# Giving the experts' matrix products 16-bit float parts with scales made on the chip, and moving the blank fills

## The chip, the core and the metric

The kernel runs on one core of a Trainium2 chip. The metric is the device time of one execution in microseconds (us), from start to end. Three runs of the kernel before gave 1024.3, 1025.4 and 1026.23 us; the median is 1025.4 us. The engines are named as in the profile: PE is the matrix engine (PEld its weight loads), DVE the vector engine, ACT the scalar engine, POOL the general engine, SP the queue that issues most loads.

## What is computed

The input is one image of 256 channels and 96x96 points (9216 tokens). A first layer normalises it over channels, makes from a low-frequency filter a factor per token, and adds a gated value projection. A second layer is a mixture of 8 experts: each token goes to the expert of its largest gate logit, up to a capacity, and the expert is a two-layer network with float32 weights. Cut to what this case touches:

```python
x = x + conv_ref(ln_c(x), ...)            # filter, query maximum, value
t = to_tokens(x)                          # 9216 x 256
logits = ln_t(t) @ gate_w + gate_b        # 8 experts
idx, prb = argmax(softmax(logits)), its probability
buf[e, pos] = ln_t(t)                     # tokens sorted to experts, capacity 1440
hmid = relu(einsum('ecd,edf->ecf', buf, w1) + b1)   # 256 -> 1024
ybuf = einsum('ecf,efd->ecd', hmid, w2) + b2        # 1024 -> 256
y = nan_to_num(ybuf[idx, pos] * prb * kept)
out = from_tokens(t + y)
```

## The kernel before

Each engine has a program of its own, written by hand; they meet only at semaphores. The tokens are taken in 18 chunks of 512 (`NCH`), and a helper (`pipeline`, or `unrolled`, which writes every turn out) gives each engine a list of stages with lags: at turn s it does stage (lag, f) on chunk s - lag. The parts in order of time:

1. Load and normalise (to about 109 us). SP loads a chunk of x (`load_x`, two buffers, each load waits for the transposes of the chunk before last), PE turns it to tokens (L1058), ACT keeps it (L494), DVE takes statistics (L677, L683), ACT normalises it (L511), PE turns it back (L1066), ACT keeps it (L498), DVE takes the largest and smallest magnitudes (L718, L722). Beside that POOL issues eight fills of `slot_rows` with a blank row (L430), one after every second chunk turned.
2. Quantise and project on the filter's waves (to 149 us). Here POOL issues six blank fills of `token_y` (L434). PE starts it once all chunks are kept and the table `basis_f`, loaded behind x on SP's queue, is there.
3. Waves back, root, query product and its maximum (to 240 us): float16 products at L1122, ACT squares (L548), POOL adds (L441), ACT roots (L554), DVE splits the root in two 32-bit parts (L817, L819), PE multiplies (L1130), DVE takes maxima (L824).
4. Value, second normalisation, routing (to about 393 us). PE: value (L1179), turn (L1066), logits (L1171), counts (L1153, L1154); DVE: gate and residual (L851, L858), statistics, routing, placing (L921 to L940); POOL scatters the rows to `slot_rows` (L450). The first expert's weights are loaded and split here.
5. The experts (402.5 to 957.7 us). 24 steps of 480 rows (`STEP`), three steps to an expert (`EXPERT_STEPS`). In a step f runs over the 8 blocks of 128 hidden units. The numbers are split in a high and a low part, and a product is the three products high x high, high x low, low x high. PE does `up` of block f (L1216, six matmuls of 480 columns), then `down` of the block three before (L1233, six more). ACT evicts the hidden block twice, to the rounded high part (L606) and to full precision (L607, `h32`); DVE subtracts for the low part (L981). `down` waits for that, and `up` for the eviction of two blocks before. After block f = 2 PE finishes the last step (`down` of block 7, then a wait for its own result and the count `step_done`, L1236 to L1238), turns the next step's rows (L1200), does `up` of block 3, and then `down` of block 0, which waits until both halves of the last result have been read out of their banks: ACT `keep_y0` (L613) and DVE `keep_y1` (L987). PE turns the result (L1249) at blocks 4 and 6, ACT scales it (L624), DVE guards it in five operations (L998 to L1006) at blocks 5 and 7, POOL scatters it (L461). Between these, at slots of (step of the expert, f) written out in tables, ACT rounds the next expert's weights in eight pieces of 512 columns (`W_SLOTS`, L577) and DVE subtracts for their low parts (`LO_SLOTS`, L951). There is one raw buffer, `w_raw`, for both weights in turn.
6. Load the results per chunk, add, turn, store (957.7 to the end at 1023.8 us).

The parts of the experts are of type float32r (4 bytes, rounded to what the array takes).

Of the kernel before, what the change touches and what calls it, by code (L numbers as in the profile page):

```python
# [31 lines left out]
P = 128  # L32
KC = C // P
NT = HW // P
CT = 4
# [22 lines left out]
FMAX = 3.4028234663852886e38  # L58

# [46 lines left out]
def program(nc, x, wT, b_qv, gate_w, gate_b, w1, w2, b12T, fwd, inv, out):  # L106
    ctx = ExitStack()
    with ctx:
# [16 lines left out]
        spare = sb("spare", [P, 2], F32)  # L125

# [144 lines left out]
        w2_loaded = sem("w2_loaded")  # L271
        w_hi = sem("w_hi")
# [8 lines left out]
        step_done = sem("step_done")  # L281
# [21 lines left out]
        W_SLOTS = [(0, f) for f in (4, 5, 6, 7)] + [(2, f) for f in (0, 1, 2, 3)]  # L303
        LO_SLOTS = [(0, 5), (0, 6), (0, 7), (1, 0)] + [(2, 1), (2, 2), (2, 4), (2, 4)]
# [15 lines left out]
        def _(sp):  # L320
# [16 lines left out]
            def load_w1(e):  # L337
                if past(e, 1):
                    hold(sp, w_lo, e * (2 * W_PARTS), held)
                sp.dma_start(w_raw[:, :].rearrange("p (u f) -> p u f", u=KC),  # L340
                             w1[bass.ds(e, 1), :, :].rearrange("e (u p) f -> p (e u) f", p=P)).then_inc(w1_loaded, 16)

            def load_w2(e):
                hold(sp, w_lo, e * (2 * W_PARTS) + W_PARTS, held)
                sp.dma_start(w_raw[:, :].rearrange("p (u c) -> p u c", u=KF),
# [4 lines left out]
            load_w1(0)  # L350
            load_w2(0)
# [48 lines left out]
        def _(pool):  # L400
# [26 lines left out]
            pool.wait_ge(made, MADE)  # L427
            for q in range(ROWS // P // BLANK):
                pool.wait_ge(x_turned, 2 * q + 2)
                pool.dma_start(slot_rows.rearrange("(p r) c -> p r c", p=P)[:, q * BLANK:(q + 1) * BLANK, :],  # L430
                               blank[:, :, :].broadcast_to([P, BLANK, ROW])).then_inc(blanks, 16)
            for q in range(NT // BLANK):
                pool.wait_ge(scaled, 3 * q + 1)
                pool.dma_start(token_y.rearrange("(p r) c -> p r c", p=P)[:, q * BLANK:(q + 1) * BLANK, :],  # L434
                               blank[:, :, 0:C].broadcast_to([P, BLANK, C])).then_inc(blanks, 16)
# [7 lines left out]
            pipeline(pool, NCH, 2, [(0, power)])  # L443
# [37 lines left out]
        def _(act):  # L481
# [87 lines left out]
            def round_w(e, b, n):  # L569

                if n == 0 and past(e, 2):
                    hold(act, step_done, (e - 1) * EXPERT_STEPS, held)
                if n % W_PARTS == 0:
                    hold(act, (w1_loaded, w2_loaded)[n // W_PARTS], e * 16 + 16, held)
                hl = (w1_hl, w2_hl)[n // W_PARTS][b][:, :, :, :].rearrange("p a u c -> p a (u c)")
                part = slice(n % W_PARTS * W_PART, (n % W_PARTS + 1) * W_PART)
                act.activation(hl[:, 0, part], w_raw[:, part], ACT.Copy).then_inc(w_hi, 1)  # L577

            def first_w1(k, m, over):

                if isinstance(k, int) and NCH - 3 <= k < NCH - 1:
                    for n in range(W_PARTS // 2):
                        round_w(0, 0, (k - (NCH - 3)) * (W_PARTS // 2) + n)
# [4 lines left out]
            pipeline(act, NCH, 6, [(3, u_normalised), (3, keep_u), (3, first_w1), (2, x1_deviation)])  # L588

            def x_rounded(s, m):  # L590
# [3 lines left out]
                act.activation(x_hl[m % 2][:, 0, :, :], banks[:, 5:7, 0:STEP], ACT.Copy).then_inc(xe_hi, 1)  # L594
                act.activation(ex[:, :, :], rows[m % 3][:, :, C:NO], ACT.Exp).then_inc(exp_done, 1)

            def hidden(s, m, f, i):
# [6 lines left out]
                bias = b1s[:, bass.ds((i * 2 + m // EXPERT_STEPS) * KF + f, 1)]  # L604
                part = banks[:, (m * KF + f) % 3, 0:STEP]
                act.activation(h_hl[f % 4][:, 0, :], part, ACT.Relu, bias=bias)  # L606
                act.activation(h32[f % 2][:, :], part, ACT.Relu, bias=bias).then_inc(h_ready, 1)  # L607

            def keep_y0(s, m, i):
                hold(act, step_done, s + 1, held)  # L610
# [750 lines left out]
```

## Time and profile before

| | |
|---|---|
| median of three runs | 1025.4 us |
| profiled execution, its time | 1025.56 us |
| its span, first to last instruction | 1023.8 us |
| PE busy | 892.1 us (87%) |
| PE weight loads busy | 766.3 us (75%) |
| DVE busy | 651.5 us (64%) |
| ACT busy | 583.6 us (57%) |
| POOL busy | 236.6 us (23%) |
| mean granted clock of PE | 0.917 |

The span is 1.8 us shorter than the time of the same execution, since the time has what lies around the instructions. Busy times count compute only. In rows of a group of instructions "x6" is their number and the time goes from the first start to the last end; in square brackets is how long the engine had been idle and what ended that. The granted clock is 1.00 at 2.4 GHz and 0.50 at 1.2 GHz.

### The profile page before, as it was taken

Reading aid. Unit: us, or ns where it says so; the run is one execution under the profiler, and the core shown is the slowest. Engines: PE = TensorE matmul, PEld = TensorE weight load, DVE = VectorE, ACT = ScalarE, POOL = GpSimd, SP = SyncE. Lnnn points to the kernel's source line nnn. Section 1 sums busy time; section 2 is a strip of 40 time slices with the busy share of each in tenths; the row PEclk is TensorE's granted clock in tenths of the full one; section 3 lists DMA queues with packets and bytes.
Section 4 is the critical chain, followed back from the end, with each engine's and each line's share of the span. In section 5 each row is a group of like instructions: output and inputs, shape, how many; then the busy total and the mean of one; then the engine's idle time right before and its main releaser. Section 6 shows DMA issues by size and latency. Waiting matters only on the chain.

```text
span 1023.8 us, 16078 instructions
## 1 busy us (share of the span) xinstructions
PE 892.1 (87%) x4924; PEld 766.3 (75%) x4924; DVE 651.5 (64%) x1441; ACT 583.6 (57%) x962; POOL 236.6 (23%) x222
## 2 busy tenths in 40 slices
PE   4655568999999977999999999999999999999455
PEld 3544555988988966888888888888888888888344
DVE  5788786998878862455665566555655665554553
ACT  5777766662444452665666556656665666555233
POOL 2010115550455561011121121111112122111300
PEclk7666697999999967999999999999999999999776
DMA  8998370000221215302320331223123305000099
GB/s 236 243 251 240 125 245 24 23 15 1 96 76 70 69 58 148 82 20 74 82 86 8 91 88 51 73 81 81 34 66 105 86 20 130 5 1 20 12 376 350
DMA packets 58536, 100.88 MB, mean 99 GB/s; under 512 B 6422, under 2 KB 37194, under 8 KB 58344
## 3 DMA queue, kind: packets, MB, share of 16 engines
q1 hardware_dynamic: 38936, 50.91, 17.7%
q0 software_dynamic: 13664, 38.93, 13.4%
q10 hardware_dynamic: 5872, 10.29, 2.6%
q8 instruction: 27, 0.44, 0.2%
q14 instruction: 37, 0.30, 0.1%
HBM read 51.76 MB, written 53.47 MB: 103 GB/s over the span
## 4 chain that ended last, share of the span: by engine, by line
PE 70%; DMA 13%; DVE 6%; issue 5%; ACT 4%; POOL 2%; ACTq 0%; DVEq 0%; POOLq 0%; SPq 0%; PEldq 0%
PE banks L1216 25%; PE banks L1233 25%; DMA work<-in_x 6%; PE banks L1179 3%; PE banks L1058 3%; DMA out_dram<-planar 3%; PE banks L1130 3%; PE banks L1066 3%; PE banks L1200 2%; DMA slot_rows<-ut,slot 2%; PE banks L1249 2%; DVE hi L817 2%; PE banks L1171 2%; POOL slot_rows L450 1%; ACT ut L511 1%
## 5 line engine op out<-in xcount | busy, mean ns | idle before, releaser
L1216 PE MATMUL banks<-x_hl,w_hl 128*128 128x480 f32 x1152 | 288.9, 386 | 0.1
L1233 PE MATMUL banks<-h_hl,w_hl 128*128 128x480 f32 x1152 | 282.2, 380 | 0.0
L981 DVE TENSOR_TENSOR h_hl<-h,h_hl 128x480 fp32r<-128x480 f32 x192 | 125.7, 655 | 218.2 <-ACT h L607 217.8
L1233 PEld LDWEIGHTS banks<-h_hl,w_hl 128*128 128x128 f32 x1152 | 216.3, 188 | 34.9
L606 ACT ACTIVATE h_hl<-banks,b12s 128x480 fp32r<-128x480 f32 x192 | 127.1, 662 | 196.4 <-PE banks L1216 192.7
L1216 PEld LDWEIGHTS banks<-x_hl,w_hl 128*128 128x128 f32 x1152 | 211.0, 188 | 32.4 <-ACT h L607 0.5
L461 POOL DMA_INDIRECT token_y<-y_rows,number x96 | 101.6, 1058 | 475.8 <-DVE y_rows L1006 440.6
L607 ACT ACTIVATE h<-banks,b12s 128x480 f32<-128x480 f32 x192 | 125.4, 653 | 0.0
L450 POOL DMA_INDIRECT slot_rows<-ut,slot x72 | 74.4, 1033 | 85.5 <-DVE slot L940 69.1
L1058 PE MATMUL banks<-ident,work 128*128 128x128 f32 x288 | 51.5, 337 | 39.1 <-DMA work<-in_x 26.2
L1058 PEld LDWEIGHTS banks<-ident,work 128*128 128x128 f32 x288 | 42.5, 177 | 45.2 <-issue 38.3
L1179 PE MATMUL banks<-wv,fc 128*128 128x256 f32 x288 | 73.4, 383 | 0.0
L1130 PE MATMUL banks<-wq_hl,hi 128*128 128x256 f32 x288 | 58.3, 294 | 1.7 <-DVE lo L819 1.7
L511 ACT ACTIVATE ut<-xt,shift,rstd 128x256 f32 (+1 forms) x72 | 37.4, 590 | 38.0 <-DMA slot_rows<-ut,slot 32.1
L677 DVE BATCH_NORM_STATS2 bn<-xt 128x6 f32<-128x256 f32 (+1 forms) x144 | 54.9, 417 | 4.7 <-issue 4.5
L441 POOL TENSOR_TENSOR work<-work,ut 128x1024 f32<-128x1024 f32 x18 | 43.1, 2396 | 45.6 <-DVE lo L819 31.1
L1066 PE MATMUL banks<-ident,total 128*128 128x128 f32 x144 | 27.9, 364 | 29.0 <-DVE total L1044 27.3
L1179 PEld LDWEIGHTS banks<-wv,fc 128*128 128x128 f32 x288 | 49.3, 190 | 4.7
L1066 PE MATMUL banks<-ident,work 128*128 128x128 f32 x144 | 32.5, 401 | 21.5 <-ACT work L511 21.3
L624 ACT ACTIVATE y_rows<-banks,prob 120x256 f32<-120x256 f32 x96 | 40.3, 471 | 18.9 <-PE banks L1249 12.9
L1130 PEld LDWEIGHTS banks<-wq_hl,hi 128*128 128x128 f32 x288 | 45.7, 192 | 5.9 <-issue 2.6
L1066 PEld LDWEIGHTS banks<-ident,total 128*128 128x128 f32 x144 | 23.3, 191 | 33.5 <-DVE total L1044 16.4
(136 smaller groups left out, 1319.5 us busy)
## 6 DMA issues: line engine op xcount, KB each, us to landing
w_raw<-in_w SPq DMA_DIRECT2D x16, 1024.0 KB, 6.1
slot_rows<-ut POOLq DMA_DIRECT2D x8, 1590.0 KB, 14.7
rows<-slot_rows SPq DMA_DIRECT2D x24, 496.9 KB, 8.2
work<-in_x SPq DMA_DIRECT2D x18, 512.0 KB, 7.9
token_y<-ut POOLq DMA_DIRECT2D x6, 1536.0 KB, 6.9
y_in<-token_y SPq DMA_DIRECT2D x18, 512.0 KB, 11.8
out_dram<-planar ACTq DMA_DIRECT2D x18, 512.0 KB, 6.4
ut<-in_inv SPq DMA_DIRECT2D x18, 96.0 KB, 1.9
```

Of the source, the lines that this page charges most:

```text
L450: pool.indirect_dma_start(out=slot_rows[:, :], out_offset=bass.IndirectOffsetOnAxis(slot[m % 3][:, j:j + 1], 0), in_=ut[:, m % 3 * CT + j, ...
L461: pool.indirect_dma_start(out=token_y[:, :], out_offset=bass.IndirectOffsetOnAxis(number[m % PAIR][:, j:j + 1], 0), in_=y_rows[m % 2][:, j ...
L606: act.activation(h_hl[f % 4][:, 0, :], part, ACT.Relu, bias=bias)
L607: act.activation(h32[f % 2][:, :], part, ACT.Relu, bias=bias).then_inc(h_ready, 1)
L677: dve.bn_stats(bn6[:, j, :], xt[:, bass.ds(k * CT + j, 1), :].rearrange("p j c -> p (j c)")).then_inc(done, 1)
L981: dve.tensor_tensor(part[:, 1, :], h32[f % 2][:, :], part[:, 0, :], ALU.subtract).then_inc(h_lo, 1)
L1058: last = pe.transpose(tokens_of(bank)[:, j, u * P:(u + 1) * P], src[:, u, j * P:(j + 1) * P], ident[:, :])
L1066: last = pe.transpose(banks[:, bank + u, j * P:(j + 1) * P], src(j)[:, u * P:(u + 1) * P], ident[:, :])
L1130: pe.matmul(out_tile, a[:, u, :], w[:, b, u, :], start=n == 0, stop=False)
L1179: pe.matmul(o, fc[:, u, bass.ds(k * CHUNK + j * P, P)], wv[:, u, :], start=u == 0, stop=False)
L1216: last = pe.matmul(o, w1_hl[b][:, wp, u, f * P:(f + 1) * P], x_hl[m % 2][:, xp, u, :], start=n == 0, stop=n == 5)
L1233: last = pe.matmul(banks[:, 3 + u, 0:STEP], w2_hl[b][:, wp, f, u * P:(u + 1) * P], part[:, hp, :], start=f == 0 and wp + hp == 0, stop=f = ...
```

## The change

The experts' parts become float16. Since float16 holds only numbers up to some 65,000, every operand gets a scale, made from a bound that the chip computes:

- Rows: times the constant 2048, both in ACT's rounding and in DVE's subtraction.
- Weights: DVE takes the largest magnitude of each of the eight pieces (`peak_w`, at slots `PEAK_SLOTS`), PE sums the peaks over partitions with a matrix of ones (`bound`, 4 columns, at `BOUND_SLOTS`), and DVE makes from it the scales, in eleven small operations per expert (`units_w1`, `units_h`, `units_w2`, at `UNIT_SLOTS`). Rounding and subtraction of the weights take the scale as a per-partition operand.
- Hidden block: both evictions take a scale operand beside the bias operand, and the bias is a scaled copy. The result's evictions take a scale operand too.

With that go other edits:

- `w_raw` is two buffers. The rounding and subtraction of weights move by one step of the expert, and the load of both weights moves ahead.
- `step_done` and PE's wait on its own last result are gone; the evictions of the result wait on `down_done` itself.
- The eight fills of `slot_rows` all wait until 16 of the 18 chunks of x have been turned, and then follow at once. The six fills of `token_y` go from part 2 into part 3, one after every second of POOL's additions.
- The stage lists of POOL in part 3, and of ACT and DVE in part 4, are written out turn by turn.
- The first expert's peaks, bounds and scales are made in part 4, one peak per chunk.

```diff
+X_GAIN = 2048.0
-        w_raw = sb("w_raw", [P, KC * FF], F32, two)
+        w_raw = [sb(f"w_raw{b}", [P, KC * FF], F32, two) for b in range(2)]
-            w1_hl.append(sb(f"w1_hl{b}", [P, 2, KC, FF], F32R, two))
-            w2_hl.append(sb(f"w2_hl{b}", [P, 2, KF, C], F32R, two))
+            w1_hl.append(sb(f"w1_hl{b}", [P, 2, KC, FF], F16, two))
+            w2_hl.append(sb(f"w2_hl{b}", [P, 2, KF, C], F16, two))
-        x_hl = [sb(f"x_hl{b}", [P, 2, KC, STEP], F32R, two) for b in range(2)]
+        x_hl = [sb(f"x_hl{b}", [P, 2, KC, STEP], F16, two) for b in range(2)]
-        h_hl = [sb(f"h_hl{b}", [P, 2, STEP], F32R, two) for b in range(4)]
+        h_hl = [sb(f"h_hl{b}", [P, 2, STEP], F16, two) for b in range(4)]
...
-        W_SLOTS = [(0, f) for f in (4, 5, 6, 7)] + [(2, f) for f in (0, 1, 2, 3)]
-        LO_SLOTS = [(0, 5), (0, 6), (0, 7), (1, 0)] + [(2, 1), (2, 2), (2, 4), (2, 4)]
+        PEAK_SLOTS = [(0, 0), (0, 1), (0, 2), (0, 4)] + [(0, 6), (1, 0), (1, 1), (1, 2)]
+        BOUND_SLOTS = [(0, 6), (1, 4)]
+        UNIT_SLOTS = [(0, 7), (1, 1), (1, 5)]
+        W_SLOTS = [(1, f) for f in (4, 5, 6, 7)] + [(2, f) for f in (0, 1, 2, 3)]
+        LO_SLOTS = [(1, 5), (1, 6), (1, 7), (2, 0)] + [(2, 1), (2, 2), (2, 4), (2, 4)]
...
             pool.wait_ge(made, MADE)
+            pool.wait_ge(x_turned, NCH - 2)
             for q in range(ROWS // P // BLANK):
-                pool.wait_ge(x_turned, 2 * q + 2)
                 pool.dma_start(slot_rows.rearrange("(p r) c -> p r c", p=P)[:, q * BLANK:(q + 1) * BLANK, :],
                                blank[:, :, :].broadcast_to([P, BLANK, ROW])).then_inc(blanks, 16)
-            for q in range(NT // BLANK):
-                pool.wait_ge(scaled, 3 * q + 1)
...
+            unrolled(NCH, 2, [(0, power), (0, blank_tokens)])
...
-                act.activation(h_hl[f % 4][:, 0, :], part, ACT.Relu, bias=bias)
-                act.activation(h32[f % 2][:, :], part, ACT.Relu, bias=bias).then_inc(h_ready, 1)
+                act.activation(h_hl[f % 4][:, 0, :], part, ACT.Relu, bias=bias, scale=unit)
+                act.activation(h32[f % 2][:, :], part, ACT.Relu, bias=bias, scale=unit).then_inc(h_ready, 1)
...
+            def peak_w(e, b, n):
+                if n % W_PARTS == 0:
+                    hold(dve, (w1_loaded, w2_loaded)[n // W_PARTS], e * 16 + 16, held)
+                part = slice(n % W_PARTS * W_PART, (n % W_PARTS + 1) * W_PART)
+                dve.tensor_reduce(peaks[:, n // W_PARTS, n % W_PARTS:n % W_PARTS + 1], w_raw[n // W_PARTS][:, part], AXX,
+                                  ALU.max, apply_absolute_value=True).then_inc(w_peaks, 1)
...
+            def bound(e, n):
+                hold(pe, w_peaks, e * (2 * W_PARTS) + (n + 1) * W_PARTS, held)
+                pe.matmul(banks[:, 6, 496 + 4 * n:500 + 4 * n], ones1[:, :], peaks[:, n, :], start=True, stop=True
+                          ).then_inc(bounded, 1)
...
                 last.then_inc(down_done, 1)
-                if f == KF - 1:
-                    pe.wait_ge(down_done, g + 1)
-                    pe.sem_inc(step_done, 1)
```

## Rows read from the trace of the kernel before

**Rows 1.** Busy time of each engine in stretches of the run.

```profile
core 0: us, PE busy (x) PEld busy (x) DVE busy (x) ACT busy (x) POOL busy (x), PEclk, DMA share, GB/s
17.40:83.60 66.20, 38.50 (x187) 33.44 (x185) 51.34 (x145) 50.22 (x86) 6.15 (x6) 0.65 1.03 249
...
240.00:366.00 126.00, 119.98 (x805) 109.16 (x804) 100.03 (x422) 54.27 (x100) 57.71 (x56) 1.00 0.19 66
...
402.50:957.70 555.20, 547.79 (x2675) 466.42 (x2673) 320.80 (x593) 335.93 (x601) 95.57 (x90) 1.00 0.23 60
```

**Rows 2.** Timeline of PE in the experts: start us, us, operation, count.

```profile
415.25 1.47 PE L1216 MATMUL banks<-x_hl,w_hl 128*128 128x480 f32 x6
...
423.11 1.47 PE L1216 MATMUL banks<-x_hl,w_hl 128*128 128x480 f32 x6
```

**Rows 3.** Timeline around the turn of a step, after block 2.

```profile
427.04 1.48 PE L1233 MATMUL banks<-h_hl,w_hl 128*128 128x480 f32 x6
...
428.82 1.01 PE L1200 MATMUL banks<-ident,rows 120*128 120x120 f32 x8 [0.30 <-PE banks L1233]
...
430.99 0.82 PE L1233 MATMUL banks<-h_hl,w_hl 128*128 128x480 f32 x3
```

**Rows 4.** Matmuls of three kinds by line: duration ns least/median/most.

```profile
L1233 PE MATMUL banks<-h_hl,w_hl x1152: 377/381/384, 408.7 to 957.3; 128*128 128x480 f32 x192
...
L1122 PE MATMUL banks<-ut,waves x72: 377/379/634, 152.8 to 224.6; 96*128 96x512 f16 x72
...
L1257 PE MATMUL banks<-ident x72: 272/273/421, 385.6 to 402.5; 128*128 128x256 bf16 x72
```

**Rows 5.** The turn one step later, with a weight piece at block 2.

```profile
451.00 0.65 ACT L607 ACTIVATE h<-banks,b12s 128x480 f32<-128x480 f32 x1
...
452.01 1.01 PE L1200 MATMUL banks<-ident,rows 120*128 120x120 f32 x8 [0.30 <-PE banks L1233]
...
452.86 0.71 DVE L987 TENSOR_SCALAR y<-banks,b12s 128x480 f32<-128x480 f32 x1
...
454.18 1.03 PE L1233 MATMUL banks<-h_hl,w_hl 128*128 128x480 f32 x4
```

**Rows 6.** ACT on 512 columns, with two per-partition operands and with none.

```profile
L540 ACT ACTIVATE work<-work,qs x18: 797/798/812, 112.3 to 144.5; 128x512 f32<-128x512 f32 x18
...
L577 ACT ACTIVATE w_hl<-w_raw x64: 613/630/635, 363.8 to 873.6; 128x512 fp32r<-128x512 f32 x64
```

**Rows 7.** By line: DVE's reduction and conversion, PE's small matmul of the logits.

```profile
L718 DVE TENSOR_REDUCE most<-fc x18: 1202/1206/1223, 17.4 to 108.7; - x12, 128x2 f32<-128x1024 f32 x6
...
L1171 PE MATMUL banks<-gate_col,work x288: 256/256/362, 254.9 to 382.2; 128*128 128x8 f32 x144
...
L769 DVE TENSOR_SCALAR qT<-banks x18: 1217/1224/1225, 115.2 to 147.1; 128x1024 bf16<-128x1024 f32 x18
```

**Rows 8.** Timeline of DVE: a small operation, and a guard of the result.

```profile
504.17 0.18 DVE L975 RECIPROCAL prob<-den 120x4 f32<-120x4 f32 x1
...
508.29 0.42 DVE L998 TENSOR_SCALAR y_bad<-y_rows 120x512 int32<-120x512 f32 x1
...
510.90 0.65 DVE L981 TENSOR_TENSOR h_hl<-h,h_hl 128x480 fp32r<-128x480 f32 x1
```

**Rows 9.** The fills: count, KB each, us to landing; their issues by line.

```profile
slot_rows<-ut POOLq DMA_DIRECT2D x8, 1590.0 KB, 14.7
...
L430 POOL DMA_DIRECT2D slot_rows<-ut x8: 1018/1018/1253, 10.8 to 85.3; - x8
```

**Rows 10.** The chain that ended last, in the first part: start us, us, what.

```profile
72.38 11.47 DMA work<-in_x
...
98.47 2.07 ACT work L511 x4
...
103.51 2.07 ACT work L511 x4
```

**Rows 11.** Timeline of POOL in the waves' part.

```profile
176.81 2.39 POOL L441 TENSOR_TENSOR work<-work,ut 128x1024 f32<-128x1024 f32 x1 [1.99 <-DVE lo L819]
```

More of the change, by code:

```diff
@@ L58 @@
 FMAX = 3.4028234663852886e38
+X_GAIN = 2048.0
+TOP = 32000.0
+TINY = 1e-30
+NORM = 256.0
 def hold(eng, semaphore, n, held):
@@ L125, in program @@
         spare = sb("spare", [P, 2], F32)
+        peaks = sb("peaks", [P, 2, 4], F32)
+        b1_peak = sb("b1_peak", [P, E], F32)
+        b1_unit = sb("b1_unit", [P, E], F32)
+        units = [sb(f"units{b}", [P, 8], F32) for b in range(2)]
+        b1_here = [sb(f"b1_here{b}", [P, KF], F32) for b in range(2)]
         one = ExitStack()
@@ L441, in power, with blank_tokens @@
                 pool.tensor_tensor(work[2 + m][:, :], work[m][:, :], im_sq[m][:, :], ALU.add).then_inc(power_ready, 1)
-            pipeline(pool, NCH, 2, [(0, power)])
+            def blank_tokens(k, m, over):
+                if k % 2 == 1 and k // 2 < NT // BLANK:
+                    q = k // 2
+                    pool.dma_start(token_y.rearrange("(p r) c -> p r c", p=P)[:, q * BLANK:(q + 1) * BLANK, :],
+                                   blank[:, :, 0:C].broadcast_to([P, BLANK, C])).then_inc(blanks, 16)
+            unrolled(NCH, 2, [(0, power), (0, blank_tokens)])
             pool.wait_ge(blanks, 16 * BLANKS)
@@ L1166, in gate_logits @@
                     pe.wait_ge(routed, (k - 1) * ROUTED + 2)
+                if k == NCH - 8:
+                    pe.wait_ge(b1_peaks, 1)
+                    pe.matmul(banks[:, 6, 480:488], ones1[:, :], b1_peak[:, :], start=True, stop=True)
+                    bound(0, 0)
+                if k == NCH - 4:
+                    bound(0, 1)
                 uT = work_uc[2 + m % 2]
@@ L1191, in _, with turn_rows @@
             unrolled(NCH, 6, [(1, value_first), (3, turn_u), (1, value_last), (4, count), (3, gate_logits)])
-            def turn_rows(s, m, loads):
+            def turn_rows(s, m, loads, units_read=None):
                 pe.wait_ge(rows_loaded[m % 3], loads)
@@ L1197, in turn_rows @@
                     pe.wait_ge(xe_lo, s)
+                if units_read is not None:
+                    pe.wait_ge(unit_steps, units_read)
                 for u in range(KC):
@@ L1271, in pair @@
                             down(i * PAIR + dm, dm, df, i)
+                        if not (last and m >= EXPERT_STEPS) and (m % EXPERT_STEPS, f) in BOUND_SLOTS:
+                            pe.wait_ge(xe_lo, i * PAIR + m + 2)
+                            bound(i * 2 + m // EXPERT_STEPS + 1, BOUND_SLOTS.index((m % EXPERT_STEPS, f)))
                         if f in (4, 6) and not (first and m == 0):
@@ L1274, in pair @@
                         if f == 2 and not (last and m == PAIR - 1):
-                            turn_rows(i * PAIR + (m + 1), m + 1, i * 32 + ((m + 1) // 3 + 1) * 16)
+                            e = i * 2 + m // EXPERT_STEPS + 1
+                            turn_rows(i * PAIR + (m + 1), m + 1, i * 32 + ((m + 1) // 3 + 1) * 16,
+                                      (None, e * UNITS + 1, e * UNITS + 8)[0 if last and m >= EXPERT_STEPS
+                                                                        else m % EXPERT_STEPS])
                 if last:
```

138 lines of the change are left out of this document (108 added, 30 removed).

## The prediction

> **What bounds the kernel now.** I read the busy times by stretch first. In the experts' stretch PE is busy 547.8 of 555.2 us at a granted clock of 1.00, DVE 320.8 and ACT 335.9 [rows 1]: PE bounds it, and 54% of the time lies there. The value and routing part is PE's too (120.0 of 126.0 us). The first part is nobody's: PE 38.5, DVE 51.3 and ACT 50.2 of 66.2 us, with the DMA engines full at 249 GB/s [rows 1]. Then the timeline of PE in the experts: six matmuls every (423.11 - 415.25) / 6 = 1.31 us, 218 ns each, with nothing between them [rows 2]. Last the turn of a step, where PE does stop: its last matmul starts at 427.04 + 5 x 0.218 = 428.13, the next could start 0.22 later at 428.35, and starts at 428.82 after the wait on PE itself [rows 3].
>
> **Matmuls.** A matmul's record is its spacing and a constant tail. The 32-bit matmul of 480 columns has a median of 381 ns; a float16 one of 512 columns 379, a bfloat16 one of 256 columns 273 [rows 4]. Between the last two the slope is 106 / 256 = 0.414 ns a column, so a 16-bit matmul of 480 columns comes to 366 ns, 15.3 less. 2 x 1152 matmuls x 15.3 ns = 35.3 us off PE's path. The bound on the other side is that nothing comes off (rival C). The Trainium skill, "TensorE: Matmul & The Clock Gate", section "Weight-path perf modes — Fast Weight Load (FWL) and DoubleRow", has a rule against this change: the array takes one element per cell per cycle whatever the element's width, so a narrower type alone speeds nothing up. By that the term would be 0. The rows disagree, 381 against 366, and I go by them.
>
> **PE's wait on itself.** 428.82 - 428.35 = 0.47 us, at 23 turns of a step: 10.8 us off PE [rows 3].
>
> **What is late next there.** `down` of block 0 waits for `keep_y1`, which stands on DVE behind the subtraction of block 2 and whatever piece sits at block 2. Before, one step in three had a piece there; now all three have (peaks at (0, 2) and (1, 2), a subtraction at (2, 2)). I count from S, the start of the step's last matmul, S = 452.01 - 0.68 = 451.33 in [rows 5]. There ACT ends the second eviction of block 2 at 451.65, S + 0.32; DVE ends `keep_y1` at 453.57, S + 2.24; PE begins `down` 0 at 454.18, S + 2.85. So 0.61 us of slack. After: the next matmul after S comes at S + 0.20 instead of S + 0.68, and what lies between (2.17 us from the turn to `down` 0) shrinks by six times 15 ns, so PE wants it at S + 2.28. ACT starts 0.08 nearer to S, since the six matmuls ahead of S are 0.09 shorter. Its two evictions now have a second per-partition operand. 512 columns take 798 ns with two such operands and 630 with none [rows 6], 84 ns an operand, so the pair ends at S + 0.32 + 0.08 + 0.17 = S + 0.57. DVE's chain is 453.57 - 451.65 = 1.92 us from there; with 0.04 to wake PE that is S + 2.53. PE waits 0.25 us. At 23 turns: +5.8 us. A peak of 512 columns I take like the subtraction it stands for (a reduction of 1024 takes 1206 [rows 7], near 0.66 for half with the fixed part). If the operand were free the wait would be 0.08, or +1.8 us; if DVE comes late by 0.4 more, +15 us. The Trainium skill, "ScalarE: Activation LUTs", section "What ACT_TABLE_LOAD costs", gives 93 ns for each pointer operand where the rows give 84; by that the term is 6.2.
>
> **New work on PE.** Two `bound` matmuls per expert for seven experts inside the stretch, 4 columns, 32-bit. The nearest row is the 8-column matmul of the logits, two records for each matmul (288 for 144), 256 ns long [rows 7]. Less the tail that the longer records have over their spacing (381 - 218 = 163 ns) each stands for some 0.1 us. Two of them and a little for a weight load that can't hide behind four columns: 0.25 us, 14 x 0.25 = +3.5 us (2 to 7).
>
> **New work on ACT and DVE.** ACT has 336 / 24 = 14.0 us of work in a step of 23.1; 8 x 0.17 and some 0.4 for the other operands make 15.8 of about 21.4. DVE has 13.4; a third of eight peaks (0.65) and eleven small operations (0.18 and a little between them [rows 8]) makes 15.8. Both fit on average. Where they crowd: DVE at step 1, blocks 5 to 7. Block 5 has the subtraction 0.66, units 0.7, a weight piece 0.69 and the guard, 2.6 from first to last [rows 8]: 4.7 against a block time of 2.44; block 6 has 1.35; block 7 has 4.0. DVE is then up to 2.9 us late. `down` runs three blocks behind `up`, 7.3 us, of which eviction and subtraction take 2.4, and ACT's own wait for DVE comes two blocks behind; so some 4 us of lateness pass unseen. I set +2 us for it (0 to 16).
>
> **The blank fills of the first part.** 8 x 1590 KB [rows 9] no longer run beside x. With no wait for x the chain of ACT, PE and ACT passes a chunk in 103.51 - 98.47 = 5.04 us [rows 10]; in the mean it took (108.7 - 17.4) / 17 = 5.37 [rows 7]. 17 x 0.33 = 5.6; a fuller PE may see a better clock than 0.65, so -6 us (-9 to -2). The fills now follow 23 us before the part's end, with the last chunk of x and `basis_f` beside them; in the trace the last fill is issued at the same point, 85.3 us [rows 9], and both came in time, so I charge nothing (the bad case is rival D). The second part needs nothing from DMA. In the third, POOL's issue of a fill takes 1.02 us [rows 9]; it waits 1.99 us between two additions [rows 11], so nothing.
>
> **Value and routing.** Eight peaks of 0.65 us on DVE, one a chunk; DVE is idle 26 of 126 us there [rows 1], 1.4 a chunk, which covers them. The chunk with the first scales has 2.1 us more, and part of it delays the count; the second load of 1 MB runs beside the scatters. +2 us (0 to 5). The stage lists written out I take at nothing. The moved loads of later weights run where DMA moves 60 GB/s [rows 1].
>
> **The sum.** -6 + 2 - 35.3 - 10.8 + 5.8 + 3.5 + 2 = -38.8 us. From 1025.56 us, the time of the profiled execution (1.8 us over its span and within 0.2 of the runs' median): **986.8 us**, say 987.
>
> **Rivals.** A: ACT and DVE keep up at the turn of a step too, since DVE's lateness never meets PE and no stall is left: 987 - 8 = 979 us. For it: 0.25 us is small beside the estimates it is made from. B: the crowded blocks reach PE. If DVE is 2 us too late for PE once an expert, 8 x 2 = 16: 1003 us. For it: every slot table is fuller; against it: DVE has a quarter of each step free even after. C: the change does not do what its types say, and 16-bit operands stream no faster than 32-bit ones, so that the 15 ns belong to something else in the experts (their 480 columns, the accumulation): the first term is 0, the slack at the turn is larger (stall 1.4), so -6 + 2 - 10.8 + 3.5 + 1.4 = -9.9: 1016 us. Against it: the records of three kinds. D: the fills, 12.7 MB, at 248 GB/s last 51 us from about 81, and `basis_f` or the last chunk wait for their end at 132; the first part's work would end near 104: +28, 1015 us. For it: a fill takes 14.7 us to land [rows 9], and a chunk of x beside one took 11.47 [rows 10]. Against it: x got through at all while fills ran. E, the other side: DVE becomes the bound through its subtraction L981, which now mixes a 32-bit and a 16-bit input and writes 16 bits. To lose all of the gain a step must come to 21.3 + 38.8 / 24 = 22.9 us; DVE has 15.8, so each of the eight would have to take 0.66 + 0.89 = 1.55 us, and from there on each further 0.1 costs 19 us; at 1.65 the time is 1045 us. Against it: writing bfloat16 from 32 bits takes DVE 1224 ns for 1024 columns, like its 32-bit work [rows 7].
>
> **How the numbers follow.** The forecast 0.55, A 0.20, B 0.10, C 0.06, D 0.06, E 0.03. The forecast's own range, from its terms' ends that are not rivals, is 980 to 995. The range for 8 in 10 takes A whole and B in: 974 (A with the first part's full 9 us) to 1004. A measurement of this kernel tells 0.2%, 2 us, from no change. All cases but E lie far below 1023: faster 0.96; same 0.01, slower 0.03, from E.
>
> **What will show it.** Medians of L1216 and L1233 near 366 ns and six matmuls every 1.22 us; 381 means C. L606 and L607 near 740 ns. At the turn of a step no idle time behind L1233's own end, but PE waiting before `down` 0 for DVE's `y`, 0.25 us; none means A. Waits of PE for DVE at other blocks mean B. The last `most` (L718) starting at about 103 instead of 108.7 us; a long PE wait ahead of part 2 means D. L981 above 1 us means E. The forecast is wrong above all if the crowding of DVE is worse than I counted, since its waits for scales add up in order.

## The result, and the profile after

The changed kernel takes 984.6 us (median of 4 runs, 983.97 to 985.45), the kernel before 1024.9 (4 runs, 1022.25 to 1026.23) on the same chip. The ratio is 0.9618, with a 95% interval of 0.9601 to 0.9635: 40 us faster. (Ratios here and below are estimated from the single runs and can differ in the third decimal from the quotient of the two medians.) The profiled execution took 983.97 us with a span of 982.0. The forecast was 987, in a range of 974 to 1004. Executions fall in a fast and a slow state, and one of those below, of the kernel without the scale operand, was slow (1073.35 us at a mean granted clock of 0.798, the others 0.921 to 0.932) and is left out of its numbers.

The page of the changed kernel has these busy times in its part 1, and these groups in its part 5 (busy us, mean ns of one, idle time just before them and what ended it).

```profile
PE 853.2 (87%) x4958; PEld 566.7 (58%) x4958; DVE 699.7 (71%) x1595; ACT 623.8 (64%) x962; POOL 245.5 (25%) x222
...
L1340 PE MATMUL banks<-x_hl,w_hl 128*128 128x480 f16 x1152 | 264.5, 366 | 0.0
L1357 PE MATMUL banks<-h_hl,w_hl 128*128 128x480 f16 x1152 | 264.1, 366 | 11.6 <-DVE y L1091 11.6
L635 ACT ACTIVATE h_hl<-banks,b_here,units 128x480 f16<-128x480 f32 x192 | 144.1, 751 | 136.8 <-PE banks L1340 132.8
L636 ACT ACTIVATE h<-banks,b_here,units 128x480 f32<-128x480 f32 x192 | 142.7, 743 | 0.0
L1082 DVE TENSOR_TENSOR h_hl<-h,h_hl 128x480 f16<-128x480 f32 x192 | 125.7, 655 | 136.7 <-ACT h L636 133.1
```

The matmul takes 366 ns where it took 381 [rows 4], `h`'s two evictions about 90 ns more than before, the subtraction L1082 (L981 before) the same 655 ns though its types are now mixed. And `down` (L1357) waits 11.6 us for DVE's `keep_y1` (L1091): the page counts from a matmul's modelled end. Counted from the start of one matmul to the start of the next, with 0.20 us for the matmul itself, it is 15.0 us in 21 of the 23 turns.

Two stretches of the changed kernel, the first part from the first `most` to the last, and the experts (PE, PEld, DVE, ACT and POOL busy, granted clock, DMA share, GB/s):

```profile
17.60:98.30 80.70, 44.02 (x251) 38.19 (x249) 68.58 (x191) 67.44 (x117) 8.35 (x8) 0.74 0.57 156
393.70:916.90 523.20, 511.59 (x2701) 268.06 (x2699) 366.36 (x726) 375.95 (x601) 98.71 (x90) 1.00 0.23 63
```

Against [rows 1] the experts' stretch is 32 us shorter, DVE and ACT have more in it (366 and 376 us for 321 and 336), and PE still fills it: 511.6 of 523.2. In the first part DMA is no longer full.

Where the time went, by the starts of landmarks in the two traces:

| part | before | after | difference | forecast |
|---|---|---|---|---|
| start to the last `most` of part 1 | 108.69 | 98.27 | -10.4 | -6 |
| from there to the first `gate_value` | 135.89 | 135.98 | +0.1 | 0 |
| first `gate_value` to the experts' first `up` | 157.97 | 159.45 | +1.5 | +2 |
| experts, first `up` to last `down` | 554.76 | 522.86 | -31.9 | -34.8 |
| last `down` to the end | 66.44 | 65.36 | -1.1 | 0 |

The median lies 2.4 us under the forecast, and the two traces differ by 41.8 us where 38.8 were forecast. That it is so near is partly luck: the first part gave 4.4 us more, the experts 2.9 less, and the other three rows 1.5 more. The last of these is not the change's: in a second profile of the unaltered changed kernel the same stretch was 66.4 us again.

The turn of a step is where the experts fell short. Two turns from the timeline of the changed kernel, the first in a step that is written out (its last `down` matmul starts at 439.46), the second in one inside the loops over pairs of experts (548.33):

```profile
439.30 0.74 ACT L636 ACTIVATE h<-banks,b_here,units 128x480 f32<-128x480 f32 x1
...
440.07 0.66 DVE L1082 TENSOR_TENSOR h_hl<-h,h_hl 128x480 f16<-128x480 f32 x1 [0.63 <-ACT h L636]
440.48 1.38 PE L1340 MATMUL banks<-x_hl,w_hl 128*128 128x480 f16 x6
440.55 0.74 ACT L645 ACTIVATE y<-banks,b12s,units 128x480 f32<-128x480 f32 x1
440.65 0.74 DVE L1033 SCALAR_TENSOR_TENSOR w_hl<-w_raw,units,w_hl 128x512 f16<-128x512 f32 x1
441.31 0.77 DVE L1091 TENSOR_SCALAR y<-banks,units,b12s 128x480 f32<-128x480 f32 x1
...
442.23 0.97 PE L1357 MATMUL banks<-h_hl,w_hl 128*128 128x480 f16 x4 [0.37 <-DVE y L1091]
...
548.41 0.74 ACT L636 ACTIVATE h<-banks,b_here,units 128x480 f32<-128x480 f32 x1
...
549.58 0.66 DVE L1082 TENSOR_TENSOR h_hl<-h,h_hl 128x480 f16<-128x480 f32 x1 [0.23 <-issue]
550.15 0.68 DVE L980 TENSOR_REDUCE peaks<-w_raw 128x1 f32<-128x512 f32 x1
550.75 0.77 DVE L1091 TENSOR_SCALAR y<-banks,units,b12s 128x480 f32<-128x480 f32 x1
...
551.67 1.17 PE L1357 MATMUL banks<-h_hl,w_hl 128*128 128x480 f16 x5 [0.94 <-DVE y L1091]
```

With S the start of the last `down` matmul, as in the prediction, PE wants block 0 of `down` at S + 2.24 (in the first turn 440.48 + 6 x 0.203 = 441.70). In the first turn a weight piece (L1033) stands ahead of `keep_y1`, which ends at 441.31 + 0.77 = S + 2.62; PE starts at S + 2.77. In the second the eviction L636 starts at S + 0.08 instead of S - 0.16 and ends at 549.15; DVE, which has four small operations besides, begins the subtraction L1082 only 0.43 us after that, and PE starts at S + 3.34. The wait is 0.46 to 0.54 us in the eight turns with a piece outside the loops (3.9 us together) and 0.71 to 1.50 in the twelve inside (10.5). In the last expert, which has no pieces to make, there is none in two turns and 0.69 us in the last, where no rows are turned and PE comes to `down` 0 at S + 1.42, before `keep_y1` ends at S + 1.96.

### The profile page after: what moved, and what is told of

It is laid out like the page before. It is cut to its first block, busy times and chain, and to the rows that moved or that the text cites. A ratio compares the mean times of both kernels' runs of the same rounds, so it can differ in the third digit from the quotient of the medians.

```text
span 982.0 us, 16258 instructions
## 1 busy us (share of the span) xinstructions
PE 853.2 (87%) x4958; PEld 566.7 (58%) x4958; DVE 699.7 (71%) x1595; ACT 623.8 (64%) x962; POOL 245.5 (25%) x222
## 4 chain that ended last, share of the span: by engine, by line
PE 62%; DVE 11%; ACT 9%; issue 8%; DMA 6%; POOL 2%; ACTq 1%; SPq 1%; DVEq 0%; POOLq 0%
PE banks L1357 20%; PE banks L1340 20%; PE banks L1176 4%; PE banks L1301 4%; PE banks L1240 4%; DMA y_in<-token_y 3%; ACT work L532 3%; PE banks L1168 2%; PE banks L1370 2%; PE banks L1293 2%; DMA slot_rows<-ut,slot 2%; DVE y L1091 2%; DVE hi L849 1%; POOL slot_rows L471 1%; DVE peaks L980 1%
## 5 line engine op out<-in xcount | busy, mean ns | idle before, releaser
L1357 PE MATMUL banks<-h_hl,w_hl 128*128 128x480 f16 x1152 | 264.1, 366 | 11.6 <-DVE y L1091 11.6
L1340 PE MATMUL banks<-x_hl,w_hl 128*128 128x480 f16 x1152 | 264.5, 366 | 0.0
L635 ACT ACTIVATE h_hl<-banks,b_here,units 128x480 f16<-128x480 f32 x192 | 144.1, 751 | 136.8 <-PE banks L1340 132.8
L1082 DVE TENSOR_TENSOR h_hl<-h,h_hl 128x480 f16<-128x480 f32 x192 | 125.7, 655 | 136.7 <-ACT h L636 133.1
L1357 PEld LDWEIGHTS banks<-h_hl,w_hl 128*128 128x128 f16 x1152 | 111.2, 98 | 137.1 <-issue 19.8
L1340 PEld LDWEIGHTS banks<-x_hl,w_hl 128*128 128x128 f16 x1152 | 112.7, 98 | 106.7 <-issue 0.2
L636 ACT ACTIVATE h<-banks,b_here,units 128x480 f32<-128x480 f32 x192 | 142.7, 743 | 0.0
L1168 PE MATMUL banks<-ident,work 128*128 128x128 f32 x288 | 50.0, 331 | 22.0 <-DMA work<-in_x 8.0
L532 ACT ACTIVATE ut<-xt,shift,rstd 128x256 f32<-128x256 f32 x72 | 37.4, 590 | 36.1 <-DMA slot_rows<-ut,slot 32.1
L1176 PE MATMUL banks<-ident,work 128*128 128x128 f32 x144 | 27.0, 349 | 36.2 <-ACT work L532 36.2
L656 ACT ACTIVATE y_rows<-banks,prob 120x256 f32<-120x256 f32 x96 | 40.2, 471 | 10.8 <-PE banks L1370 8.6
L1033 DVE SCALAR_TENSOR_TENSOR w_hl<-w_raw,units,w_hl 128x512 f16<-128x512 f32 x64 | 46.7, 746 | 0.2
## 6 DMA issues: line engine op xcount, KB each, us to landing
slot_rows<-ut POOLq DMA_DIRECT2D x8, 1590.0 KB, 35.2
```

The costliest lines, as they stand in the source:

```text
L532: last = act.activation(tile(j), xt[:, bass.ds(k * CT + j, 1), :].rearrange("p j c -> p (j c)"), ACT.Identity, bias=shift[b][:, j:j + 1], ...
L636: act.activation(h32[f % 2][:, :], part, ACT.Relu, bias=bias, scale=unit).then_inc(h_ready, 1)
L1082: dve.tensor_tensor(part[:, 1, :], h32[f % 2][:, :], part[:, 0, :], ALU.subtract).then_inc(h_lo, 1)
L1168: last = pe.transpose(tokens_of(bank)[:, j, u * P:(u + 1) * P], src[:, u, j * P:(j + 1) * P], ident[:, :])
L1176: last = pe.transpose(banks[:, bank + u, j * P:(j + 1) * P], src(j)[:, u * P:(u + 1) * P], ident[:, :])
L1340: last = pe.matmul(o, w1_hl[b][:, wp, u, f * P:(f + 1) * P], x_hl[m % 2][:, xp, u, :], start=n == 0, stop=n == 5)
```

## The experiments

Theory 1: the experts' gain is the type's (15 ns a matmul) and the wait's that PE had on itself; it is given back in part at the turn of a step, where `keep_y1` stands on DVE behind a piece for the next expert. Its rivals: the type gives nothing and the stages around it do; or the give-back comes not from that piece but from the loops, whose waits stand against register values (theory 2), or from the slower evictions. For the first part: the fills took DMA from x, or only moved.

The runs were made on three chips; whether one of them is the chip of the first result is not known. There the kernel before takes 1031.8, 1030.8 and 1034.1 us, the changed one 985.3 on the last of them. So ratios are against the kernel before on the same chip, and comparisons between kernels go by their stretch of experts, which repeats: 522.86 and 522.84 us in two profiles of the changed kernel.

**The types alone.** The kernel before, with the experts' parts declared as float16 and nothing else changed: the scales and bounds of the changed kernel are not in it.

```diff
-            w1_hl.append(sb(f"w1_hl{b}", [P, 2, KC, FF], F32R, two))
-            w2_hl.append(sb(f"w2_hl{b}", [P, 2, KF, C], F32R, two))
+            w1_hl.append(sb(f"w1_hl{b}", [P, 2, KC, FF], F16, two))
+            w2_hl.append(sb(f"w2_hl{b}", [P, 2, KF, C], F16, two))
...
-        x_hl = [sb(f"x_hl{b}", [P, 2, KC, STEP], F32R, two) for b in range(2)]
+        x_hl = [sb(f"x_hl{b}", [P, 2, KC, STEP], F16, two) for b in range(2)]
...
-        h_hl = [sb(f"h_hl{b}", [P, 2, STEP], F32R, two) for b in range(4)]
+        h_hl = [sb(f"h_hl{b}", [P, 2, STEP], F16, two) for b in range(4)]
```

> The kernel before with only the four kinds of experts' parts (w1_hl, w2_hl, x_hl, h_hl) declared float16 instead of float32r: no scales, no peaks, no moved work. Theory 1, the type makes the matmul shorter: medians of L1216 and L1233 fall from 381 to 366 ns, 2304 x 15.3 ns = 35 us, and nothing takes it back, since PE's wait on itself still covers the result's evictions: 989 to 990 us. Theory 2, the shorter matmul of the changed kernel comes from something else: 1025 us. The scales are left out, so the low-order accuracy of the products differs from the reference.

994.4 us against 1031.8, ratio 0.9641 (0.9603 to 0.9678). The experts take 517.3 us, 37.5 less than before. The groups of instructions by line:

```profile
L1216 PE MATMUL banks<-x_hl,w_hl 128*128 128x480 f16 x1152 | 264.4, 366 | 0.1
L1233 PE MATMUL banks<-h_hl,w_hl 128*128 128x480 f16 x1152 | 264.2, 366 | 0.0
L606 ACT ACTIVATE h_hl<-banks,b12s 128x480 f16<-128x480 f32 x192 | 127.0, 662 | 166.1 <-PE banks L1216 151.2 <-DVE h_hl L981 10.6 <-issue 4.2
L981 DVE TENSOR_TENSOR h_hl<-h,h_hl 128x480 f16<-128x480 f32 x192 | 125.6, 655 | 184.0 <-ACT h L607 182.2
```

The type by itself gives the whole of it; the forecast's 35.3 was 2.2 short. By the starts, 2208 matmuls that another instruction follows without a gap are spaced 218.7 ns in the mean in the kernel before and 202.5 here, 35.7 us; and the passage from the last transpose to the second matmul behind it, in 69 places, takes 1.4 us less in all. (The 989 to 990 us expected were reckoned from the 1025 of the first runs.) The parts of weights and of data changed their type together, and a weight load went from 188 to 98 ns with the spacing; whether the loads or the streamed columns give the 16 ns no run tells. PE waits 0.1 us for `keep_y1` here, since its wait on itself is still there (11.2 us in 23 turns, as before) and no second operand slows the evictions. This kernel's experts are 5.6 us shorter than the changed kernel's: scales and bounds, with the wait on itself gone, cost that much net.

**The fills alone.** The kernel before, with the blank fills of the first part moved behind x and the later ones onto POOL's slots of the third part.

```diff
+            pool.wait_ge(x_turned, NCH - 2)
             for q in range(ROWS // P // BLANK):
-                pool.wait_ge(x_turned, 2 * q + 2)
...
-            for q in range(NT // BLANK):
-                pool.wait_ge(scaled, 3 * q + 1)
-                pool.dma_start(token_y.rearrange("(p r) c -> p r c", p=P)[:, q * BLANK:(q + 1) * BLANK, :],
...
-            pipeline(pool, NCH, 2, [(0, power)])
+            unrolled(NCH, 2, [(0, power), (0, blank_tokens)])
```

> The kernel before with only the blank fills moved (slot_rows after 16 chunks turned, token_y into POOL's additions of part 3). The changed kernel's last `most` starts at 98.3 instead of 108.7 us. Theory 1, the fills' move alone gives that, 10 us: 1015 us. Theory 2, it gives only the 6 us of the prediction and the rest is from other edits: 1019 us. In part 3 the moved fills cost at most 0.5 us.

1014.9 us against 1031.8, ratio 0.9847 (0.9811 to 0.9884). The experts are as before, 554.95 us. The last `most` starts at 98.9 us, in the types' kernel, where the fills are as before, at 115.0. One line of each, `fills_only` first, then the types' kernel:

```profile
L720 DVE TENSOR_REDUCE most<-fc x18: 1202/1204/1222, 17.2 to 98.9; - x12, 128x2 f32<-128x1024 f32 x6
```

```profile
L718 DVE TENSOR_REDUCE most<-fc x18: 1201/1203/1223, 17.5 to 115.0; - x12, 128x2 f32<-128x1024 f32 x6
```

All the gain of the first part is the fills', and its size is not a fixed one: with the fills beside x the last `most` came at 108.7 us in the first trace, and at 110.4 and 115.0 in two kernels on one chip whose first parts are the same, without them at 98.3 and 98.9. This would account for the times of the kernel before, medians of 1025 to 1034 us in four sets of runs, where the changed kernel takes 984.6 and 985.3 in two. It is not shown: no profile of the kernel before was taken beside the slower ones.

**The wait on itself alone.** The kernel before without it; ACT and DVE wait for `down_done` as in the changed kernel.

```diff
-                if f == KF - 1:
-                    pe.wait_ge(down_done, g + 1)
-                    pe.sem_inc(step_done, 1)
...
-                dve.wait_ge(step_done, s + 1)
+                dve.wait_ge(down_done, s * KF + KF)
```

> The kernel before with only PE's wait on its own last result and step_done taken out; the evictions wait on down_done. The wait cost 11.2 us at 22 turns. Theory 1, at two steps in three nothing stands behind block 2 on DVE and the gain is kept, at the third keep_y1 is late by up to 0.5 us: -11 + 3, 1016 to 1017 us. Theory 2, the eviction takes the wait's whole place at every step: 1025 us. Theory 3, all of it is gained: 1014 us.

1020.9 us against 1031.8, ratio 0.9906 (0.9877 to 0.9935); the experts 545.3, 9.5 less. Of the 11.2 us that this wait cost in the kernel before, 1.5 came back as waits for `keep_y1`: 0.28 at each of the four turns inside the loops that have a piece, 0.26 at the last turn, and 0.03 or less at the three outside that have one. So in the kernel before the two waits already lay over each other there, and the loops already cost.

**The wait put back into the changed kernel.**

```diff
+                if f == KF - 1:
+                    pe.wait_ge(down_done, g + 1)
+                    pe.sem_inc(step_done, 1)
...
-                dve.wait_ge(down_done, s * KF + KF)
+                dve.wait_ge(step_done, s + 1)
```

> The changed kernel with PE's wait on its own last result and step_done put back. In the changed kernel PE waits before down of block 0 for keep_y1, 15 us in 21 turns. Theory 1, both waits cover the same time, so the one put back only takes the other's place: 985 to 987 us. Theory 2, they add up: 984.6 + 11 = 996 us.

988.7 us, ratio 0.9591 (0.9556 to 0.9626); the experts 525.7, only 2.8 more than the changed kernel's. PE's waits in it, totals, times and the longest:

```profile
PE banks L1325 <- PE banks L1358: 6.4, 18, 0.5
...
PE banks L1358 <- DVE y L1092: 2.1, 6, 0.7
```

Counted by starts, 11.6 us go to the wait on itself in 22 turns and 4.0 to `keep_y1`, instead of none and 15.0; the rest of the 2.8 us stands mostly at `bound` matmuls (1.2) and at the transposes of rows (0.8). In the changed kernel the removal of this wait is worth 2.8 us, in the kernel before it was worth 9.5: the 11 us moved some 2 us on, from the turn to `down` 0. Theory 1 holds.

**`keep_y1` ahead of the piece.** DVE does the piece of block 2 one block later, behind `keep_y1`; `pieces` holds the three loops over slots as they were.

```diff
+                        if f == 3:
+                            pieces(i, m, 2, last)
                         rest_h(s, m, f)
-                        if not (last and m >= EXPERT_STEPS):
...
+                        if f != 2:
+                            pieces(i, m, f, last)
```

> The changed kernel with DVE's piece of block 2 (peaks at (0, 2) and (1, 2), weight subtraction at (2, 2)) put behind keep_y1 instead of ahead of it. Theory 1, that piece is what PE waits for before down of block 0 (15.0 us in 21 turns): the wait all but goes, the experts' stretch falls from 522.9 to 508 to 510 us, the ratio to the kernel before to 0.947 to 0.950. Theory 2, PE waits for something else in that place (the read-out of the bank itself, ACT): the ratio stays at 0.962.

974.9 us against 1030.8, ratio 0.9457 (0.9428 to 0.9486). The experts take 513.6 us, 9.3 less than the changed kernel's, where 13 to 15 were expected. PE's waits before `down` 0 by the page's count, in the changed kernel (L1357) and in this one (L1363), totals, times and the longest:

```profile
PE banks L1357 <- DVE y L1091: 11.6, 21, 1.3
```

```profile
PE banks L1363 <- DVE y L1091: 2.1, 4, 0.9
```

At the eight turns outside the loops that had a piece PE now starts `down` 0 at S + 2.24, with no wait; by starts 4.0 us are left, 3.3 in the twelve turns inside the loops and 0.7 in the last turn of all. Theory 1 holds for the larger part: the piece was 11 of the 15 us of waits. What it missed is what the loops add.

**The loops of ACT and DVE written out**, the piece left where it was.

```diff
-            with act.Fori(1, PAIRS - 1) as i:
+            for i in range(1, PAIRS - 1):
...
-            with dve.Fori(1, PAIRS - 1) as i:
+            for i in range(1, PAIRS - 1):
```

> The changed kernel with ACT's and DVE's loop over the two middle pairs of experts written out, so that their waits are on constants. In the 12 looped steps PE's wait at block 0 is 0.7 to 1.5 us, in the others 0.46 to 0.53. Theory 1, the register work of the looped waits makes that difference: the 12 steps fall to 0.5 us each, some 5 us less, the experts' stretch near 518 us. Theory 2, it comes from the weights' loads or the crowded slots: no change, 522.9 us.

978.2 us, ratio 0.9487 (0.9459 to 0.9515); the experts 518.4, 4.5 less. Every turn with a piece now has a wait of 0.46 to 0.53 us, as outside the loops; the timeline at the turn that answers to the second (S is 549.10):

```profile
549.57 0.75 ACT L645 ACTIVATE y<-banks,b12s,units 128x480 f32<-128x480 f32 x1
550.02 1.01 PEld L1340 LDWEIGHTS banks<-x_hl,w_hl 128*128 128x128 f16 x6
550.12 1.38 PE L1340 MATMUL banks<-x_hl,w_hl 128*128 128x480 f16 x6
550.88 0.77 DVE L1091 TENSOR_SCALAR y<-banks,units,b12s 128x480 f32<-128x480 f32 x1
...
551.80 0.97 PE L1357 MATMUL banks<-h_hl,w_hl 128*128 128x480 f16 x4 [0.30 <-DVE y L1091]
```

`keep_y1` starts at S + 1.78 and PE at S + 2.70, where the looped one had S + 2.42 and S + 3.34. So the loops cost 4.5 us. The edit takes register values and branches from both engines at once, so which of these costs it is not told. (This is theory 2 of the list at the head of this section; in the run's own expectation it is theory 1.)

**Both.**

> Both of the edits above. With the wait at block 0 gone the looped waits have nothing left to delay on PE: the same stretch as with the first edit alone, 508 to 510 us (theory 1). If the looped waits cost at other blocks too, 3 us or more below it (theory 2).

971.2 us (970.0 to 972.8), ratio 0.9423 (0.9394 to 0.9452). The experts take 510.6 us, PE is busy 509.9 of them, and the wait for `keep_y1` is gone but for 0.7 us at the last turn. Its line of the windows:

```profile
392.50:903.20 510.70, 509.87 (x2702) 269.14 (x2699) 366.07 (x726) 375.33 (x601) 99.69 (x90) 1.00 0.23 65
```

The loops cost 3.0 us beyond the piece, and they cost it at block 0, where the first edit had left 3.3 us of waits inside them: the expectation had taken that wait for gone already, and its other theory had the cost at other blocks. All in all 12.3 us come off where 14.3 us of waits went. Some 2 us are given back at the second `bound` matmul of each of seven experts: from the last `down` matmul of the block to the next `up` there are 0.97 us in three of them and 1.17 to 1.20 in four, where the changed kernel has 0.81. Why the `bound` matmuls start later there is open.

**The scale operand.** The changed kernel with a constant in place of the hidden part's scale; the hidden scale is left out of the computation.

```diff
-                act.activation(h_hl[f % 4][:, 0, :], part, ACT.Relu, bias=bias, scale=unit)
-                act.activation(h32[f % 2][:, :], part, ACT.Relu, bias=bias, scale=unit).then_inc(h_ready, 1)
+                act.activation(h_hl[f % 4][:, 0, :], part, ACT.Relu, bias=bias, scale=2.0 ** -9)
+                act.activation(h32[f % 2][:, :], part, ACT.Relu, bias=bias, scale=2.0 ** -9).then_inc(h_ready, 1)
```

> The changed kernel with a constant scale instead of the per-partition operand in the two evictions of a hidden block (the hidden scale is left out of the computation; its steps on DVE stay). Theory 1, the operand's 84 to 93 ns an eviction lie on the chain to keep_y1: L635 and L636 fall by that, the wait at 21 turns by 0.17 to 0.19 us each, the experts' stretch from 522.9 to about 519 us. Theory 2, only DVE's own order sets that chain: 522.9 us.

980.5 us (median of three runs), ratio 0.9507 (0.9472 to 0.9543); the experts 519.2, 3.6 less, as expected. L636 falls from 743 ns to 653, and at a turn outside the loops PE starts `down` 0 at S + 2.52 instead of S + 2.70: two operands, 0.18 us. One of three contributors to the wait, and the smallest.

**The changed kernel again**, unaltered, beside the next one.

> The changed kernel itself, unaltered, on this chip, so that the kernels with edits can be set against it: 984 to 988 us, last `most` at 98 to 99 us, experts' stretch 522.9 us.

985.3 us against 1034.1, ratio 0.9518 (0.9486 to 0.955); last `most` at 98.27, experts 522.84. The changed kernel's trace repeats itself, and the ratio doesn't: it was 0.9618, and the two intervals lie apart. What differs is the kernel before.

**Each chunk of x turned twice by PE**, on top of "both": does the first part's chain go faster when PE is kept busier?

```diff
-                to_tokens(2 * m, work_uc[m]).then_inc(x_turned, 1)
+                to_tokens(2 * m, work_uc[m])
+                to_tokens(2 * m, work_uc[m]).then_inc(x_turned, 1)
```

> The kernel with both edits (keep_y1 first, loops of ACT and DVE written out), and each chunk of x turned twice by PE, the second over the first, so that PE has less idle time in the first part. Theory 1, the pace of the first part with its x in time is set by the chain ACT, PE, ACT, and that by PE's granted clock: eight transposes take 1.97 us at 0.5 and 1.10 at 1.0, a chunk 5.04 or 4.41, in the mean 4.75 at a clock of 0.74. With more activity the clock rises, the pace nears 4.4 to 4.5 although PE has more to do, and the kernel loses 4 to 5 us against 971. Theory 2, the pace is that of ACT and DVE or of x's loads: no gain, or up to 8 us more if the doubled transposes come onto the path.

970.7 us, ratio 0.938 (0.9354 to 0.9407). Two windows over the first part, of this kernel and then of "both" without it:

```profile
18.00:98.00 80.00, 47.07 (x367) 42.38 (x365) 70.76 (x197) 70.27 (x119) 8.35 (x8) 0.91 0.60 161
```

```profile
18.00:97.00 79.00, 41.30 (x248) 36.03 (x248) 67.77 (x190) 67.00 (x117) 8.37 (x8) 0.78 0.58 155
```

The first and the last `most` of both, in the same order:

```profile
L750 DVE TENSOR_REDUCE most<-fc x18: 1202/1203/1221, 18.6 to 95.4; - x12, 128x2 f32<-128x1024 f32 x6
```

```profile
L750 DVE TENSOR_REDUCE most<-fc x18: 1202/1205/1222, 17.6 to 97.0; - x12, 128x2 f32<-128x1024 f32 x6
```

The granted clock rose from 0.78 to 0.91, and a chunk passes in (95.4 - 18.6) / 17 = 4.52 us instead of (97.0 - 17.6) / 17 = 4.67. The last `most` came only 1.6 us earlier, not 4 to 5, for three reasons that the rows show: the kernel it is set against was already at 4.67, not at the 4.75 that was expected; the clock did not reach 1.00 (at 87.35 and 92.39 us the turns still took 1.97 us each); and the first `most` came 1.0 us later. The pace itself is what the expectation's two paces give. On a straight line from 5.04 us at a clock of 0.50 to 4.41 at 1.00, a clock of 0.91 is 4.52, and 0.78 is 4.69; the changed kernel has 4.75 at 0.74, where the line has 4.74, and the fills alone 4.81 at 0.72, where it has 4.76. So theory 1 holds for the pace, and missed the size. From the first `gate_value` to the experts' first `up` it took 162.5 us instead of 159.6, so nothing is left of the gain (970.7 and 971.2); why is open. Beside the changed kernel on one chip, the kernel with both edits and the doubled turns takes 970.7 us against 985.3.

## Why the prediction was right, and which steps of it failed

**Matmuls (forecast -35.3).** Right in mechanism and nearly in size: 366 ns, as worked out from two slopes, and -37.5 us for the types alone. Rival C is out. The Trainium skill, "TensorE: Matmul & The Clock Gate", section "Weight-path perf modes — Fast Weight Load (FWL) and DoubleRow", has an element per cell per cycle whatever its width, by which this term would be 0; by the runs it is not 0, between the 32-bit type of the kernel before and float16 (381 ns and 366, a spacing of 218.7 and 202.5); as said, they leave open whether the array or the weight loads make the difference.

**PE's wait on itself (-10.8).** 11.2 us by the trace of before, 9.5 by the run without it, less what came back there. But it has that worth only where nothing is late next: in the changed kernel it is 2.8.

**What is late next (+5.8).** This is the step that failed: the place, the cause and the sign were right, and the size was 15.0. At turns with a piece outside the loops the forecast had 0.25 us; there are 0.46 (0.53 where the piece is a subtraction). Its own terms were each a little off: PE wants `down` 0 at S + 2.24, not 2.28; `keep_y1` ends at S + 2.55, not 2.49, since it has a scale operand of its own and takes 0.77 us for 0.71 [rows 5], which the prediction left out; and PE starts 0.15 us after that end (551.80 after 551.65 above), not 0.04, a figure that the prediction had used as the wake of an engine and that doesn't hold for PE here. With a slack of nothing each of these is paid in full: 0.04 + 0.06 + 0.11 = 0.21 a turn. And inside the loops ACT begins its second eviction 0.25 us later in its turn, which the prediction didn't have at all: it read one turn, one outside the loops, and multiplied by 23. The trace of before shows it: at the four turns inside the loops with a piece `keep_y1` ends at S + 2.50 (S is 590.60 in the first), at those outside at S + 2.24. Written out, the loops give back 4.5 us. Rival A (no stall) is out.

**Evictions.** 751 and 743 ns for 662 and 653: 90 ns for a second operand, where the rows gave 84. The Trainium skill, "ScalarE: Activation LUTs", section "What ACT_TABLE_LOAD costs", has 93 for each pointer operand, and the trace agrees within 4.

**`bound` matmuls (+3.5).** Smaller: without a `bound` matmul the stretch from the last `down` matmul to the next `up` takes 0.64 us, with it 0.81, in 13 slots, and in the one slot where no result is turned it costs 0.14; 13 x 0.17 + 0.14 = 2.3 us.

**Crowded blocks (+2, rival B at +16).** Nothing: apart from the turn, PE waits in the experts 0.15 us in all. E is out too: the mixed subtraction takes the same 655 ns, where E needed 1550.

These terms together: -37.5 - 11.2 + 15.0 + 2.3 = -31.4, measured -31.9. The +9.2 of the turn stand against -2.2, -0.4, -1.2 and -2.0 in the others, so that the experts' total, too, is nearer than its terms.

**The fills (-6).** -10.4. The mechanism held, and the step that was mis-sized is the pace of a chunk without them: 5.04 us was read from one chunk [rows 10], in which the turns ran at the lower clock. After, the mean is (98.27 - 17.58) / 17 = 4.75, since the granted clock over the part is 0.74 for 0.65, and the turns of a chunk take either of two times, as PE's timeline of the changed kernel shows:

```profile
81.43 1.09 PE L1176 MATMUL banks<-ident,work 128*128 128x128 f32 x8 [1.61 <-ACT work L532]
...
85.84 1.09 PE L1176 MATMUL banks<-ident,work 128*128 128x128 f32 x8 [2.44 <-ACT work L532]
90.17 1.97 PE L1176 MATMUL banks<-ident,work 128*128 128x128 f32 x8 [3.24 <-ACT work L532]
95.21 1.97 PE L1176 MATMUL banks<-ident,work 128*128 128x128 f32 x8 [3.07 <-ACT work L532]
```

They took 1.97 us at 1.2 GHz and 1.09 at 2.4; the chunk between the first two passed in 85.84 - 81.43 = 4.41 us, the one between the last two in 5.04. The run with doubled turns bears it out, a higher clock and a shorter pace by these two figures. The prediction named the better clock and took 0.4 us for it, rather than working out the two paces. Rival D is out, since the fills starved nothing. The issues of the changed kernel, KB each and us to landing, and `basis_f`:

```profile
slot_rows<-ut POOLq DMA_DIRECT2D x8, 1590.0 KB, 35.2
...
work<-in_x SPq DMA_DIRECT2D x18, 512.0 KB, 3.6
```

```profile
basis_f<-in_fwd SPq DMA_DIRECT2D x1, 1242.0 KB, 8.3
```

The fills are all issued from 74.6 to 81.9 us and take 35.2 to land, for 14.7 [rows 9]; nobody waits for them, and `basis_f` comes in 8.3 us.

**Value part (+2).** +1.5, inside its own range.

**Two slips in the sums of the rivals.** Rival A with the first part's full 9 us is 979 - 3 = 976, where the range has 974; and rival C leaves out the +2 of the crowded blocks. No conclusion hangs on either.

## What to carry to other kernels

A wait taken off the bounding engine is worth its length only up to the next thing that is late: before costing it, measure for each turn, inside loops and outside, when that next input is ready and when it is wanted, and put what releases the bounding engine ahead of work that has slack. Here the removal gave 2.8 us, and 12.3 more came only from the order on DVE and from loops written out. Price a type change from two records of other shapes of the narrower type; and where a stretch shares DMA with fills, expect its gain to differ from one set of runs to the next (here ratios of 0.962 and 0.952 for the same two kernels).

## What the runs showed of the hardware that was not expected

- A turn inside a hardware loop of ACT and DVE, whose waits stand against register values, began the second eviction 0.25 us later than the same turn written out in eleven of twelve steps and 1.00 us in one, and the loops cost 4.5 us over the twelve.
- PE started 0.15 us after the end of the DVE instruction that it waited for, at every such turn.
- 12.7 MB of fills beside the loads of x made the first part 10 us longer in one trace and 11 and 16 us in two traces of another set of runs; without them, in the changed kernel and with the fills alone, it ended within 0.7 us of the same time. A load of x took 3.6 us to land instead of 7.9.
- Doubling PE's turns in the first part raised the granted clock of that stretch from 0.78 to 0.91 and shortened a chunk from 4.67 to 4.52 us, although PE had more to do.
- A weight load took 98 ns with float16 and 188 with the 32-bit type of the kernel before.
